# The order of the three passes in a split-precision product: both passes with the high weights first

**Profiler page.** How to read it: one execution, slowest core, us unless ns; L and a number is a source line. 1 busy time by engine, 2 the same in 40 slices (tenths; PEclk the granted TensorE clock), 3 DMA queues, 4 the chain that set the end, 5 groups by cost and what they waited for, 6 DMA issues and landing times.

```text
span 79.5 us, 1247 instructions
## 1 busy us (share of the span) xinstructions
PE 72.4 (91%) x361; PEld 57.8 (73%) x361; DVE 69.4 (87%) x141; ACT 50.9 (64%) x108; POOL 55.5 (70%) x58
## 2 busy tenths in 40 slices
PE   3997979999999999999989999999959999999850
PEld 3743948888687886888768876688648996999720
DVE  0484999999999999999999999999999897587960
ACT  6119657988969658787935632998502649897400
POOL 6077998999999999506326049977976498476910
PEclk9999999999999999999999999999999999999997
DMA  0999999900000000000000000000000000000131
GB/s 18 219 260 378 345 404 395 356 32 0 0 0 8 4 0 4 0 0 0 0 0 0 0 0 0 8 4 0 0 0 0 0 0 0 0 0 8 66 132 66
DMA packets 3030, 5.38 MB, mean 68 GB/s; under 512 B 336, under 2 KB 1104, under 8 KB 3024
## 3 DMA queue, kind: packets, MB, share of 16 engines
q1 hardware_dynamic: 3024, 5.31, 19.7%
HBM read 4.78 MB, written 0.52 MB: 67 GB/s over the span
## 4 chain that ended last, share of the span: by engine, by line
DVE 47%; PE 28%; issue 7%; ACT 5%; DMA 5%; POOL 3%; SPq 1%; ACTq 0%; DVEq 0%; POOLq 0%
DVE msk L541 16%; DVE hl L548 15%; DVE gated L558 9%; PE hid L703 6%; PE hid L707 6%; PE hid L704 5%; DMA we<-w_experts 5%; PE outp L707 3%; PE outp L703 3%; PE outp L704 2%; DVE stats L497 2%; POOL acc L311 2%; ACT weh L366 2%; ACT gbc L401 2%; DVE fh L576 1%
## 5 line engine op out<-in xcount | busy, mean ns | idle before, releaser
L311 POOL TENSOR_TENSOR acc<-acc,gated 128x512 f32<-128x512 f32 (+1 forms) x16 | 21.3, 1331 | 8.9 <-DVE gated L558 8.8
L407 ACT ACTIVATE hh<-hid 128x512 fp32r<-128x512 f32 x32 | 19.1, 601 | 7.1 <-PE hid L707 6.4
L548 DVE SCALAR_TENSOR_TENSOR hl<-hid,hh 128x512 fp32r<-128x512 f32 x32 | 21.6, 677 | 0.0
L541 DVE SCALAR_TENSOR_TENSOR msk<-ids,chl 128x512 fp32r<-128x512 int32 x15 | 19.0, 1265 | 0.0
L703 PE MATMUL hid<-nh,weh 128*128 128x512 f32 (+1 forms) x34 | 13.3, 391 | 0.4 <-ACT nh L394 0.4
L703 PE MATMUL outp<-hh,weh 128*128 128x512 f32 (+1 forms) x32 | 12.7, 396 | 0.9 <-DVE gated L558 0.9
L707 PE MATMUL hid<-nl,weh 128*128 128x512 f32 (+1 forms) x34 | 13.1, 384 | 0.1
L704 PE MATMUL hid<-nh,wel 128*128 128x512 f32 (+1 forms) x34 | 12.8, 378 | 0.0
L401 ACT ACTIVATE gbc<-gate_ps 128x512 f32<-128x512 f32 x16 | 9.6, 600 | 4.5 <-PE gate_ps L699 4.4
L707 PE MATMUL outp<-hl,weh 128*128 128x512 f32 (+1 forms) x32 | 12.4, 387 | 0.1
L266 POOL TENSOR_TENSOR wel<-we,weh 128x512 fp32r<-128x512 f32 (+1 forms) x10 | 11.6, 1173 | 1.3 <-ACT weh L366 1.2
(11 more groups left out here) (74 smaller groups left out, 140.0 us busy)
## 6 DMA issues: line engine op xcount, KB each, us to landing
we<-w_experts SPq DMA_DIRECT2D x8, 256.0 KB, 6.3
wf<-w_ffn SPq DMA_DIRECT2D x1, 576.0 KB, 8.1
cw<-ctx_kt SPq DMA_DIRECT2D x2, 256.0 KB, 5.8
ids<-ids_kt SPq DMA_DIRECT2D x2, 256.0 KB, 6.0
acc<-x_feat SPq DMA_DIRECT2D x1, 512.0 KB, 6.5
out_feat<-res SPq DMA_DIRECT2D x4, 128.0 KB, 1.7
xt<-x_tok SPq DMA_DIRECT2D x2, 128.0 KB, 2.5
xt<-x_tok SPq DMA_DIRECT2D x1, 256.0 KB, 5.0
```

The source lines that it names most:

```text
L311: nc.gpsimd.tensor_tensor(a, a, gated[:, n % 2, c], ALU.add).then_inc(acc_done, 1)
L407: nc.scalar.activation(hh[:, m % HR, :], hid[m % HR][:, :], ACT.Relu).then_inc(hh_ready, 1)
L541: nc.vector.scalar_tensor_tensor(out=msk[:, n % MR, :], in0=half(ids, h), scalar=float(n % E), in1=half(chl, h).bitcast(f32), op0=ALU.is_e ...
L548: nc.vector.scalar_tensor_tensor(out=hl[:, m % HR, :], in0=hid[m % HR][:, :], scalar=0.0, in1=hh[:, m % HR, :].bitcast(f32), op0=ALU.max, ...
```

**Timings so far.**

| what | before |
|---|---|
| time, median of 3 runs | 82.33 us (81.38 to 82.83) |
| span of the profiled execution | 79.5 us |
| busy ScalarE (ACT), GpSimd (POOL) | 50.9 us, 55.5 us |
| chain that ended last | VectorE 47%, TensorE 28%, issue 7%, ScalarE 5%, DMA 5%, GpSimd 3% |
| its largest lines | msk L541 16%, hl L548 15%, gated L558 9%, hid L703 6%, hid L707 6%, hid L704 5% |
| granted TensorE clock | full in the slices up to the last |

**Reference program.**

```python
x = x + _L0_xattn_ref(_layernorm(x), ctx_512, itok, proj_in, proj_out)
x = x + _L0_ffn_ref(_layernorm(x), w_gate, w_up, w_down)
# _L0_xattn_ref: 8 experts, 128 -> 256 -> 128, each token sums 64 weighted choices
h = relu(einsum('edi,bsi->bsed', proj_in, x))
o = einsum('eid,bsed->bsei', proj_out, h)
gate = einsum('bks,bkse->bse', weights, one_hot(ensembles, E))
return einsum('bsei,bse->bsi', o, gate)
# _L0_ffn_ref: 128 -> 384 -> 128, integer weights scaled by 1/127
h = silu(einsum('bsd,hd->bsh', x, wg)) * einsum('bsd,hd->bsh', x, wu)
return einsum('bsh,dh->bsd', h, wd)
```

**Change tried.** In `first_products_by_quarters`, `first_product` and `gate_up` the pass with the low weights becomes the last of the three. The waits for the low weights and for the low activations move with their passes. `second_product`, `last_products_by_quarters` and `down` keep their order.

```diff
--- before.py
+++ after.py
@@ -706,17 +706,25 @@
             def by_lo(dst, wh, xl, stop=True):
                 return nc.tensor.matmul(dst, wh, xl, start=False, stop=stop)
 
+            def high_weights(dst, wh, xh, xl):
+                nc.tensor.matmul(dst, wh, xh, start=True, stop=False)
+                nc.tensor.matmul(dst, wh, xl, start=False, stop=False)
+
+            def low_weights(dst, wl, xh):
+                return nc.tensor.matmul(dst, wl, xh, start=False, stop=True)
+
             def first_products_by_quarters():
 
-                pe.wait_ge(w_lo, 1)
+                pe.wait_ge(w_hi, 1)
                 for q in range(2):
                     pe.wait_ge(nh_ready, q + 1)
+                    pe.wait_ge(nl_ready, q + 1)
                     for m in range(CH):
                         w = slice(m * P, (m + 1) * P)
-                        by_hi(quarter(hid[m], q), weh[:, 0, w], wel[:, 0, w], quarter(nh, q))
-                        if m == 0:
-                            pe.wait_ge(nl_ready, q + 1)
-                        last = by_lo(quarter(hid[m], q), weh[:, 0, w], quarter(nl, q))
+                        high_weights(quarter(hid[m], q), weh[:, 0, w], quarter(nh, q), quarter(nl, q))
+                        if q == 0 and m == 0:
+                            pe.wait_ge(w_lo, 1)
+                        last = low_weights(quarter(hid[m], q), wel[:, 0, w], quarter(nh, q))
                         if q == 1:
                             last.then_inc(hid_done, 1)
 
@@ -724,16 +732,18 @@
                 n, c = m // CH, m % CH
                 h, e = n // E, n % E
                 if c == 0 and h == 0:
-                    pe.wait_ge(w_lo, 2 * e + 1)
+                    pe.wait_ge(w_hi, e + 1)
                 if c == 0 and e == 0:
                     pe.wait_ge(nh_ready, BEHIND)
                 if m >= HR:
                     pe.wait_ge(hl_ready, m - HR + 1)
                 w = slice(c * P, (c + 1) * P)
-                by_hi(hid[m % HR][:, :], weh[:, e, w], wel[:, e, w], half(nh, h))
                 if c == 0 and e == 0:
                     pe.wait_ge(nl_ready, BEHIND)
-                by_lo(hid[m % HR][:, :], weh[:, e, w], half(nl, h)).then_inc(hid_done, 1)
+                high_weights(hid[m % HR][:, :], weh[:, e, w], half(nh, h), half(nl, h))
+                if c == 0 and h == 0:
+                    pe.wait_ge(w_lo, 2 * e + 1)
+                low_weights(hid[m % HR][:, :], wel[:, e, w], half(nh, h)).then_inc(hid_done, 1)
 
             def second_product(m):
                 n, c = m // CH, m % CH
@@ -786,10 +796,10 @@
                 if c == 0:
                     pe.wait_ge(nh_ready, BEHIND + max(1, q))
                 for b, (dst, w) in enumerate(blocks):
-                    by_hi(dst, wfh[:, w], wfl[:, w], xh)
                     if c == 0 and b == 0:
                         pe.wait_ge(nl_ready, BEHIND + max(1, q))
-                    last = by_lo(dst, wfh[:, w], xl)
+                    high_weights(dst, wfh[:, w], xh, xl)
+                    last = low_weights(dst, wfl[:, w], xh)
                 last.then_inc(up_done, 1)
 
             def down(k):
```

**Predicted.** VectorE was taken to set the pace in the expert steps (47% of the chain's span, TensorE 28%). Terms of 0 + 0 + 0.12 us took 82.33 to about 82.45 us, range 81.5 to 83.3 us.

**After the run.** Run time went up by 0.75%.

| | before | changed |
|---|---|---|
| median of 20 runs each | 82.03 us | 82.50 us |
| ratio to before | 1 | 1.0075, interval 1.0041 to 1.0108 |
| span of the profiled execution | 79.5 us | 81.1 us |
| TensorE passes and weight loads | 361 and 361 | 361 and 361 |

The changed kernel is slower by 0.0075 x 82.03 = 0.62 us (0.34 to 0.89 us). That is under 2%, but clear of noise. The ratio is taken from the faster executions of each kernel, so it is not that of the two medians of all 20, which lie 0.47 us apart; the size of the loss is less certain than its direction. The two spans differ by more, 1.6 us. The profiled execution of the changed kernel was one of its longer ones, at 82.94 us against the median of 82.50 us, so the spans can't be subtracted from each other; shorter stretches between two landmarks can.

The account below looks back on a forecast made before the run.

Parts of the forecast that it names:

- Gate and up of the third quarter: Gate and up, third quarter: one 256-column pass comes behind the wait for `nl`, costing 0.12 us that reaches the end.
- The start: Kernel start: first quarter ends some 0.2 us later; about 0.5 us of slack on VectorE swallows it, 0 us.
- The second half's first product: Second half's first product: wait before 31.34 us costs one pass, 0.23 us, which doesn't reach the end, 0 us.
- The strongest rival: Gate and up and first products: two passes in a row on same weights skip changing weights, saving 1.1 us.

**Why the prediction was right in direction and range, and too small in size.**

I forecast 82.45 us against 82.33 us, slower by 0.12 us. The median came out at 82.50 us, within the range of 81.5 to 83.3 us, and the kernel was slower as forecast; but the loss was 0.62 us (0.34 to 0.89 us), so its size was five times what I had summed up. That 82.45 and 82.50 us lie so close is luck: the 82.33 us that I started from was the median of three runs, and 20 runs gave 82.03 us. The difference of the medians, 0.47 us, is four times my 0.12 us.

**The main cause.** Each wait for the low part of the activations was moved ahead of both passes with the high weights, so that a pass that doesn't read that part waits for it too. At the third quarter of gate and up, `nl` comes last, and TensorE is packed from there almost to the end. The next block started 0.58 us after `nl` in the changed kernel and 0.28 us after it before, and the stretch from the first pass of gate and up to the end took 16.45 us against 16.13 us: +0.32 us. With the change made in gate and up alone that stretch took 16.46 us, and without it there, in four other kernels, 16.15 to 16.16 us. These 0.32 us are about half of the 0.62 us; the rest belongs to other places, and its cause is not shown.

**Gate and up of the third quarter, the step that failed.** I said that one pass of 256 columns, 0.12 us, comes behind the wait. The place and the mechanism were right, the term was mis-sized: the diff puts the wait ahead of two passes, so three come behind it where one did before. It measured 0.32 us. With the wait moved between the two high passes, so that two passes come behind it, one more than before, as I had reckoned, the stretch took 16.27 us, 0.14 us over before. I had counted by how many places the pass that needs `nl` moves, and not the passes behind the line on which the wait stands.

**The start.** I said that the first quarter ends 0.2 us later and that 0.5 us of slack on VectorE swallows it. At 2.4 GHz the slack did hold, though the delay was larger, for the same reason as above: with the start changed alone the first `hh` came 0.31 us later after `nl` than before, VectorE didn't idle for it, and the ratio was 1.0000 (0.9956 to 1.0044). But TensorE's first passes ran at 1.2 GHz in five of eight profiles, and partly in a sixth, and two of the five had the start untouched and the full warm-up. There the slack is 0.13 us or none (with gate and up changed alone the first `hh` was done at about 10.94 us and `chl`, VectorE's operation ahead of the one that needs it, at 11.07 us), the delay is 0.46 us, and VectorE idled 0.34 us for `hh` in the changed kernel. From `nl` to VectorE's second mask it took 4.88 and 4.89 us with the new start and 4.58 us in two kernels with the old one, +0.30 us. I had taken the one clock level that its trace showed for the only one.

How often an execution starts at the lower level, and so what this adds to the median, no run here shows. By subtraction 0.62 - 0.32 = 0.30 us are left, with the interval 0.02 to 0.57 us; by the medians it would be 0.47 - 0.32 = 0.15 us. With one warm-up product instead of nine, so that the first passes run at 1.2 GHz, changing the start raised the ratio to before from 1.0036 to 1.0050, which is 0.11 us with intervals that overlap. That the start makes up the rest is argued, not shown, and two rivals are open. With the new start VectorE's own operations there were longer in both profiles that began at 2.4 GHz (from `nl` to the second mask 5.76 and 5.68 us, against 4.48 us before), which may be scatter or may come of the order. And the first pass began 0.59 us after `nh` was done rather than 0.15 us, which lengthens TensorE's idle time ahead of it: with the full warm-up that idle time was 0.27 to 0.64 us in the three profiles that began at 2.4 GHz and 0.83 to 1.46 us in the three that began at 1.2 GHz, so the change may make the lower level more frequent.

The Trainium skill, "TensorE: Matmul & The Clock Gate", section "What's actually happening", says that TensorE is throttled to 1.2 GHz until activity releases it, and that the point where it changes over differs from run to run. The traces agree: with nine warm-up products the profile of before had the full level from its first real pass on, that of gate and up alone rose at 11.1 us, that of the changed kernel at 14.3 us. For the spread the section gives 500 ns either way; the last two lie 3.2 us apart, which is far more, and the measurement decides.

**The second half's first product.** I said that the wait near 31 us costs one pass, 0.23 us, and doesn't reach the end. It doesn't: with the first product changed alone TensorE waited 0.76 us there, longer than I said for the same reason as above, and the stretch around it, from VectorE's second mask to the first pass of gate and up, took 48.64 us against 48.62 us. In the profile of the changed kernel there was no wait at all, since TensorE was late: `nl` was done at 32.60 us and its pass came at 33.11 us.

**The strongest rival.** It was that two passes in a row on the same weights run faster, for 1.1 us. They don't: 361 weight loads stay, and starts stay 0.12 us apart for 256 columns and 0.23 us for 512. The Trainium skill, the same page, section "Step-by-step: what each phase is for", says that the next weights are loaded while the running product goes on. The traces agree: loads of 0.19 us under passes 0.23 us apart, in either order. With 256 columns the loads, again 0.19 us each, start 0.12 us apart like their passes, and overlap one another. The change took no load away and brought no pass nearer to the next.

**What to carry to other kernels.**

When passes of an accumulation change places, look for each wait at the passes behind it and not only at the pass that needs it: an engine that works in order holds all of them back. Put the operand that comes last into the last pass; an order by shared weights gained nothing here, where each pass loads its weights anyway and the load is hidden. A slack read from one trace holds for the clock level of that trace and for the lengths that its operations had there.

**What the runs showed of the hardware.**

TensorE can fall back to the lower level soon after the warm-up. With gate and up changed alone, where nothing of the start was touched, the nine warm-up products ended at 5.02 us, TensorE idled 1.29 us ahead of its first pass, and its granted clock by windows (window, length, busy us of each engine, granted clock, DMA share, GB/s) was:

```profile
5.00:7.00 2.00, 0.86 (x5) 0.40 (x4) 1.10 (x5) 0.66 (x2) 1.26 (x3) 1.00 0.94 304
7.00:8.00 1.00, 0.00 (x0) 0.01 (x1) 0.10 (x1) 1.00 (x3) 0.99 (x2) 0.85 0.98 324
8.00:9.00 1.00, 0.98 (x4) 1.00 (x5) 1.00 (x3) 0.78 (x2) 1.00 (x2) 0.50 1.10 381
```

So the clock went from 2.4 to 1.2 GHz within 7 to 8 us, after a stretch in which TensorE did the four transposes (5.58 to 6.73 us) and then waited. In the changed kernel the same view reads 1.00 from 9 to 12 us while 256-column passes start 0.21 us apart, as they do where it reads 0.50; the spacing of like passes shows the level where the granted clock doesn't.

The same subtraction on VectorE (`chl`, 64x512) took 1.10 or 1.65 us from one profile to the next, a difference nearly as large as the whole effect that was looked for. And VectorE's first mask (128x512) took 0.68 us in the profiles where GpSimd was idle for most of that time, as in that of the changed kernel (mask 12.17 to 12.85 us, GpSimd idle from 10.67 to 12.83 us), and 1.07 to 1.76 us in those where GpSimd ran a subtraction beside it, as with the start changed alone (mask 11.20 to 12.81 us, GpSimd's subtraction 10.99 to 12.26 us).
